# Making the attention values of batches 1 to 3 inside the unrolled loop, and a reordered expert tail

## The edit

The values of batch 0 alone are made before the loop, their low part by VectorE in place of GpSimd. Those of batches 1 to 3 are made in the last iteration of the batch before: ScalarE writes the high part over the buffer of parity 0, GpSimd subtracts for the low part and then clears that batch's accumulator rows, and a transfer inside SBUF copies both parts to the buffer of parity 1. The stores to and loads from DRAM are gone, the clearing is split in four, and the attention loop is fully unrolled on TensorE, ScalarE and VectorE. GpSimd's first subtraction on the attention weights waits for the last low transposes. Behind the loop the down weights wait for the fourth gather, and the roots stand behind the gather of their step. Returned rows lie in DRAM so that each partition's blocks are next to each other, and the end has five groups (4, 4, 4, 4 and 2 blocks) in place of four (4, 4, 6 and 4).

```diff
-ROOT_BEFORE_STEP = {0: 1, 1: 2, 2: 3, 4: 4, 5: 5, 6: 6, 10: 7, 12: 8}
+ROOT_IN_STEP = {0: 1, 1: 2, 2: 3, 3: 4, 4: 5, 5: 6, 9: 7, 11: 8}
...
-END = tuple(slice(n, m) for n, m in zip((SPLIT, 18, 22, 28), (18, 22, 28, NT)))
+END = tuple(slice(n, m) for n, m in zip((SPLIT, 18, 22, 26, 30), (18, 22, 26, 30, NT)))
...
-        def each_iteration(eng, iteration, end=ITERS):
-            iteration(0, 0)
-            with eng.Fori(1, IPB) as it:
-                iteration(it, 1)
-            for it in range(IPB, ROW_LAST):
-                iteration(it, it)
-            with eng.Fori(ROW_LAST, end) as it:
-                iteration(it, ROW_LAST)
-            for it in range(end, ITERS):
-                iteration(it, it)
+        def each_iteration(iteration):
+            for it in range(ITERS):
+                iteration(it, it)
...
-            def store_rows_of_x(b):
-                sp.wait_ge(xn_hi_ready, b + 1)
-                sp.wait_ge(xn_lo_ready, b + 1)
-                for part, rows_part in enumerate((xn_hi, xn_lo)):
-                    sp.dma_start(xn_dram[b, part], rows_part[b].bitcast(F32)).then_inc(parts_stored[b], 16)
...
+            def copy_values():
+                for val in (val_hi, val_lo):
+                    sp.dma_start(val[1][:].bitcast(F32), val[0][:].bitcast(F32)).then_inc(val_loaded[1], 16)
...
-                    if new_batch:
-                        if par == 0:
-                            sp.wait_ge(parts_stored[new_batch], NVAL)
-                        need(sp, pv_done, 16 * (it - 1) + 8 * par + 8)
-                        load_values(new_batch, par)
+                    if new_batch and par == 1:
+                        sp.wait_ge(xn_hi_ready, new_batch + 1)
+                        sp.wait_ge(xn_lo_ready, new_batch + 1)
+                        sp.wait_ge(pv_done, 16 * it)
+                        copy_values()
...
-            sp.wait_ge(rows_loaded[0], 16)
+            sp.wait_ge(rows_loaded[UNROLL - 1], 16)
             load_down(slice(0, 8))
...
+            def returned(i):
+                return back_dram[i][0:TOPK * SIZE[i] * P, :].rearrange("(p n) c -> p n c", p=P)
...
-                    sp.dma_start(back[k][:, n, :], back_dram[phase][choices, :].rearrange("(n p) c -> p n c", p=P)).then_inc(back_loaded[i], 16)
+                    first = k * SIZE[1] + n.start - SPLIT
+                    sp.dma_start(back[k][:, n, :], returned(1)[:, first:first + n.stop - n.start, :]).then_inc(back_loaded[i], 16)
...
+            def clear_acc(b):
+                pool.memset(acc[:, b * TB:(b + 1) * TB, :], 0.0).then_inc(acc_cleared, 1)
+
             def low_rows(b):
+                rows = slice(b * TB, (b + 1) * TB)
                 pool.wait_ge(xn_hi_ready, b + 1)
-                pool.tensor_tensor(by_rows(xn_lo[b])[:, :, 0:ONES], xn[:, b * TB:(b + 1) * TB, 0:ONES],
-                                   by_rows(xn_hi[b])[:, :, 0:ONES], ALU.subtract).then_inc(xn_lo_ready, 1)
+                pool.tensor_tensor(val_lo[0][:, :, 0:ONES], xn[:, rows, 0:ONES], val_hi[0][:, :, 0:ONES], ALU.subtract
+                                   ).then_inc(xn_lo_ready, 1)
+                pool.wait_ge(xn_lo_ready, b + 1)
+                clear_acc(b)
...
             def fold_weights():
                 pool.wait_ge(w_loaded, 32)
+                pool.wait_ge(xt_lo_ready, NB)
                 pool.tensor_tensor(w_all[:], w_all[:], w_last, ALU.subtract).then_inc(w_less_last, 1)
-                pool.wait_ge(xn_lo_ready, NB)
-                pool.wait_ge(xt_psum, NB)
-                pool.memset(acc[:], 0.0).then_inc(const_ready, 1)
+                pool.wait_ge(xn_lo_ready, 1)
+                pool.wait_ge(xt_psum, 1)
+                clear_acc(0)
...
-            for b in range(NB):
-                low_rows(b)
             fold_weights()
...
+                if it % IPB == IPB - 1 and it < ITERS - 1:
+                    low_rows(it // IPB + 1)
...
             for j in range(-LOOK, NTILE + BEHIND):
-                if j in ROOT_BEFORE_STEP:
-                    i = ROOT_BEFORE_STEP[j]
-                    root(TAIL_ROOTS[i], NB + i)
...
                     pool.indirect_dma_start(rows[n % UNROLL], None, zn_dram[int(n >= TILES[0])][:],
                                             bass.IndirectOffsetOnAxis(token_of[:, n:n + 1], 0)).then_inc(rows_loaded[n % UNROLL], 16)
+                if j in ROOT_IN_STEP:
+                    i = ROOT_IN_STEP[j]
+                    root(TAIL_ROOTS[i], NB + i)
...
-                    elif low >= IPB:
-                        pe.wait_ge(val_loaded[par], NVAL * (it // IPB))
+                    else:
+                        pe.wait_ge(xn_hi_ready, it // IPB + 1)
+                        pe.wait_ge(xn_lo_ready, it // IPB + 1)
...
-                act.activation(by_rows(xn_hi[b])[:, :, 0:ONES], xn[:, b * TB:(b + 1) * TB, 0:ONES], ACT.Copy
+                act.activation(val_hi[0][:, :, 0:ONES], xn[:, b * TB:(b + 1) * TB, 0:ONES], ACT.Copy
...
                 if b >= 2:
                     high_transposes(b - 1)
-                high_rows(b)
             high_transposes(NB - 1)
...
+                        if k == AHEAD + 1 and par == 1 and it % IPB == IPB - 1 and it < ITERS - 1:
+                            act.wait_ge(pv_done, 16 * it + GROUPS)
+                            high_rows(it // IPB + 1)
...
+            low_rows()
             low_transposes(NB - 1)
...
-                    if low == 0 and slot == GROUPS + 1:
-
-                        dve.wait_ge(const_ready, ACC_CLEARED)
+                    if it % IPB == 0 and slot == GROUPS + 1:
+
+                        dve.wait_ge(acc_cleared, it // IPB + 1)
```

More of the change, by code:

```diff
@@ L76 @@
 BIG = 3.0e38
-CONSTS = 18 + PACKED
+CONSTS = 17 + PACKED
 WINDOW = 4
@@ L84 @@
 GU_END = GU_FIRST + NGU // 2
-ACC_CLEARED = 7
+CONSTS_LATER = 6
 ACT_UNITS = 3
@@ L121, in sem @@
             return ctx.enter_context(nc.semaphore(name))
-        xn_dram = dram("xn_dram", [NB, 2, P, TB * C])
         zn_dram = [dram(f"zn_dram{i}", [SIZE[i] * P, C]) for i in range(PHASES)]
@@ L208, in build @@
         xt_hi, xt_lo = ([halves(xt[b][part]) for b in range(NB)] for part in range(2))
-        xn_hi = [val_halves(val_hi[0]), e_hi[RING - 2][:, 0:2, :], e_hi[RING - 1][:, 0:2, :], val_halves(val_hi[1])]
-        xn_lo = [val_halves(val_lo[0]), e_hi[RING - 2][:, 2:4, :], e_hi[RING - 1][:, 2:4, :], val_halves(val_lo[1])]
         xn = acc
@@ L309, in build @@
         xn_lo_ready = sem("xn_lo_ready")
-        parts_stored = [sem(f"parts_stored{b}") for b in range(NB)]
+        acc_cleared = sem("acc_cleared")
         stack_loaded = [sem(f"stack_loaded{i}") for i in range(2)]
@@ L398, in blk @@
             return t[:, bass.ds(n, 1), :].rearrange("p a c -> p (a c)")
-        def each_iteration(eng, iteration, end=ITERS):
-            iteration(0, 0)
-            with eng.Fori(1, IPB) as it:
-                iteration(it, 1)
-            for it in range(IPB, ROW_LAST):
-                iteration(it, it)
-            with eng.Fori(ROW_LAST, end) as it:
-                iteration(it, ROW_LAST)
-            for it in range(end, ITERS):
-                iteration(it, it)
-        def staging_free(eng, k):
-            if k in (RING - 2, RING - 1):
-                eng.wait_ge(parts_stored[k - RING + 3], NVAL)
+        def each_iteration(iteration):
+            for it in range(ITERS):
+                iteration(it, it)
         def item(it, low, lag):
@@ L482, in load_stacks @@
                                          xt[b][part][first:first + 2 * HS, :].bitcast(F32)).then_inc(stack_loaded[par], 16)
-            def load_values(b, par):
-                for part, val in enumerate((val_hi, val_lo)):
-                    sp.dma_start(val[par][:].rearrange("p n c -> p (n c)").bitcast(F32), xn_dram[b, part]).then_inc(val_loaded[par], 16)
+            def copy_values():
+                for val in (val_hi, val_lo):
+                    sp.dma_start(val[1][:].bitcast(F32), val[0][:].bitcast(F32)).then_inc(val_loaded[1], 16)
             sp.wait_ge(xt_hi_ready, 1)
@@ L491, in _ @@
             load_stacks(0, 1)
-            for b in (1, 2, 3):
-                store_rows_of_x(b)
-            sp.wait_ge(parts_stored[NB - 1], NVAL)
+            sp.wait_ge(xn_hi_ready, 1)
             sp.wait_ge(xn_lo_ready, 1)
-            for val in (val_hi, val_lo):
-                sp.dma_start(val[1][:].bitcast(F32), val[0][:].bitcast(F32)).then_inc(val_loaded[1], 16)
+            copy_values()
             def store_rows(m):
@@ L582, in _ @@
             for k in range(TOPK):
-                sp.dma_start(back_first[k][:], back_dram[0][k * SPLIT * P:(k + 1) * SPLIT * P, :].rearrange("(n p) c -> p n c", p=P)
+                sp.dma_start(back_first[k][:], returned(0)[:, k * SPLIT:(k + 1) * SPLIT, :]
                              ).then_inc(first_back_loaded, 16)
@@ L594, in _ @@
                 for k in range(TOPK):
-                    phase = int(n.start >= SPLIT)
```

(70 more changed lines are left out.)

## The computation

```python
x = layernorm(L0_attn_x)                       # (4, 1024, 128)
y = x.reshape(b, t, 16, 8).transpose(0, 2, 1, 3)
attn = softmax(einsum('bhtk,bhsk->bhts', y, y) / sqrt(8))
o = einsum('bhts,bsc->bhtc', attn, x)          # values: all 128 channels of the normalised rows
x = x0 + layernorm(o.transpose(0, 2, 1, 3).reshape(b, t, 16 * 128) @ weight)
...
h = z + layer_norm(z) @ attn_w.T               # z = layernorm(x)
t = layer_norm(h).reshape(-1, 128)
comb = softmax of the two largest of t @ gate_w.T, per token
out = sum over experts e: comb[:, e] * (silu(t @ gate_proj[e].T) * (t @ up_proj[e].T)) @ down_proj[e].T
x = x + layernorm(h + out)
```

## The kernel as it stood

| what | value |
|---|---|
| time, median of 3 runs | 1317.92 us (1316.63 to 1318.43) |
| profiled execution, its own time | 1318.0 us |
| its span in the trace | 1316.2 us |
| busy share PE / DVE / ACT / POOL | 94% / 85% / 84% / 26% |
| PE busy in 600 to 930 us (inside the loop) | 330.00 of 330 us |
| PE busy in 35 to 65 us (start of the loop) | 21.61 of 30 us |
| PE busy in 1000 to 1100 us (end of the loop, start of the tail) | 91.77 of 100 us |
| PE busy in 1290 to 1316 us (end groups) | 0.00 of 26 us |

### One profiled run, no edit

How to read it: one execution, slowest core, us unless ns; L and a number is a source line. 1 busy time by engine, 2 the same in 40 slices (tenths; PEclk the granted TensorE clock), 3 DMA queues, 4 the chain that set the end, 5 groups by cost and what they waited for, 6 DMA issues and landing times.

```text
span 1316.2 us, 22098 instructions
## 1 busy us (share of the span) xinstructions
PE 1242.2 (94%) x6901; PEld 968.8 (74%) x6901; DVE 1118.8 (85%) x2098; ACT 1104.4 (84%) x1006; POOL 345.1 (26%) x399
## 2 busy tenths in 40 slices
PE   2699999999999999999999999999999899999990
PEld 2477777777777777777777777777777688888880
DVE  6888888889999999999999999999999876846655
ACT  4899999999999999999899999999999465666664
POOL 6500000000202111111111111000035377577763
PEclk9999999999999999999999999999999999999996
DMA  7422211232222224331414143221212612131224
GB/s 180 152 41 41 38 32 32 56 73 41 57 57 57 60 57 99 82 76 40 86 39 95 30 106 85 55 37 33 37 33 101 234 31 73 37 105 53 59 54 114
DMA packets 54044, 91.00 MB, mean 69 GB/s; under 512 B 12816, under 2 KB 33424, under 8 KB 52816
## 3 DMA queue, kind: packets, MB, share of 16 engines
q1 hardware_dynamic: 48976, 79.80, 26.3%
q0 software_dynamic: 4992, 10.23, 2.9%
HBM read 34.54 MB, written 20.84 MB: 42 GB/s over the span
## 4 chain that ended last, share of the span: by engine, by line
PE 85%; DVE 6%; issue 2%; DMA 2%; POOL 1%; ACT 1%; SPq 0%; DVEq 0%; ACTq 0%
PE ps_acc L845 37%; PE ps_acc L852 17%; PE ps_acc L866 8%; PE ps_s L821 8%; PE ps_s L1064 6%; PE ps_acc L1044 5%; PE ps_acc L1034 2%; DMA rows<-zn_dram,token_of 1%; DVE e_lo L1597 1%; DVE e_hi L1585 1%; DVE acc L1275 1%; PE ps_acc L887 1%; PE ps_acc L1074 1%; DVE stats L1265 1%; ACT e_full L1161 1%
## 5 line engine op out<-in xcount | busy, mean ns | idle before, releaser
L1597 DVE TENSOR_TENSOR e_lo<-e_full,e_hi 128x2048 fp32r<-128x2048 f32 x256 | 592.4, 2314 | 59.7 <-ACT e_hi L1169 55.3
L1161 ACT ACTIVATE e_full<-ps_s 128x2048 f32<-128x2048 f32 x256 | 481.9, 1882 | 70.3 <-PE ps_s L821 57.4
L845 PE MATMUL ps_acc<-e_hi,val_hi 128*128 128x512 f32 x1024 | 430.8, 421 | 0.0
L845 PE MATMUL ps_acc<-e_hi,val_lo 128*128 128x512 f32 x1024 | 403.0, 394 | 0.0
L1169 ACT ACTIVATE e_hi<-e_full 128x1536 fp32r<-128x1536 f32 x256 | 381.1, 1489 | 8.5
L852 PE MATMUL ps_acc<-e_lo,val_hi 128*128 128x512 f32 x1024 | 274.4, 390 | 0.0
L845 PEld LDWEIGHTS ps_acc<-e_hi,val_hi 128*128 128x128 f32 x1024 | 192.6, 188 | 91.6 <-issue 56.0
L852 PEld LDWEIGHTS ps_acc<-e_lo,val_hi 128*128 128x128 f32 x1024 | 192.5, 188 | 41.6
L845 PEld LDWEIGHTS ps_acc<-e_hi,val_lo 128*128 128x128 f32 x1024 | 193.3, 189 | 33.4
L1324 DVE SCALAR_TENSOR_TENSOR acc<-ps_acc,z_inv,acc 128x128 f32<-128x128 f32 (+1 forms) x512 | 143.8, 343 | 2.3
L690 POOL TENSOR_TENSOR var_res<-mv_res,eps_rows 128x2 f32<-128x2 f32 x24 | 5.0, 208 | 525.6 <-DVE mv_res L1339 525.6
(11 more groups left out here) (205 smaller groups left out, 1163.5 us busy)
## 6 DMA issues: line engine op xcount, KB each, us to landing
stack_l<-xt SPq DMA_DIRECT2D x256, 64.0 KB, 2.4
stack_r<-xt SPq DMA_DIRECT2D x256, 64.0 KB, 2.5
gu_chunk<-gu_w SPq DMA_DIRECT2D x16, 256.0 KB, 3.7
gu_dram<-gu_chunk_hi SPq DMA_DIRECT2D x16, 256.0 KB, 2.9
gu_dram<-gu_chunk_lo SPq DMA_DIRECT2D x16, 256.0 KB, 3.2
gu_hi<-gu_dram SPq DMA_DIRECT2D x4, 1024.0 KB, 4.9
gu_lo<-gu_dram SPq DMA_DIRECT2D x2, 2048.0 KB, 7.9
val_hi<-xn_dram SPq DMA_DIRECT2D x6, 512.0 KB, 3.5
```

The costliest lines, as they stand in the source:

```text
L845: pe.matmul(ps_acc[half][:, head, :], v[par][:, s, :], e_hi[k % RING][:, u, :], start=(i == 0 and head not in begun), stop=False)
L1161: act.activation(e_full[:, k % 2], ps_s[:], ACT.Exp, scale=SCALE).then_inc(exp_done, 1)
L1597: dve.tensor_tensor(lo[:], full, hi[:], ALU.subtract).then_inc(split_done, 1)
```

## Forecast, written ahead of the run

TensorE has no gap in the loop, so time can move only in three stretches where it waits: loop's start 6, tail's start 5, end 2, less 1 lost in the loop, 12 us in all. Predicted 1306 us, range 1300 to 1312.

## Measured

Run time stayed within half a per cent, down by 0.21%.

| | before | after |
|---|---|---|
| time, median | 1317.62 us (1316.63 to 1318.47) | 1315.34 us (1313.87 to 1316.71) |
| ratio after / before | | 0.9979, 95% interval 0.9970 to 0.9988 |
| profiled execution, its own time | 1318.0 us | 1316.07 us |
| its span | 1316.2 us | 1314.3 us |

The account below looks back on a forecast made before the run.

Parts of the forecast that it names:

- Loop's start: At the loop's start, GpSimd's low values and most clearing leave VectorE's way: about 4 us plus 2 us, 6 us won.
- The loop: In the loop, GpSimd's low values and clearing hold up VectorE three times, mostly absorbed by its lead: 1 us lost.
- Start of the tail, the down weights: At the tail's start, down weights loaded behind the fourth gather no longer load beside a gather on the chain: 3 us back.
- Start of the tail, the roots: At the tail's start, gathers no longer stand behind a root that waits for VectorE's statistics: 2 us won.
- The end: At the kernel's end, a last group of two blocks, smaller sums and contiguous loads, less the extra group's cost: 2 us won.

## Looking back

### Why the prediction was wrong in its size

The direction was right (0.93 for faster; 1317.62 us became 1315.34), the size was not: 12 us were forecast, 2.3 came, and the time lies above the range of 1300 to 1312. Of the forecast's gains only the one at the loop's start came, so the direction rests on that term alone. The main cause of the outcome: at the loop's start 5.0 us are won, because GpSimd no longer holds up VectorE; in the expert tail 3.0 us of them are given back, because four of the roots of the last layer norms now stand, in GpSimd's queue, ahead of scatters that were already due. The later down weights (3 us forecast) and the shorter end (2 us) gave nothing. With all eight roots at their old place the kernel took 1312.38 us.

**Loop's start: 6 us forecast, 5.0 measured; right, with a term a little too large.** It was to come from GpSimd's low values and clearing leaving VectorE's way. Four normalising instructions of VectorE went from 5.24 to 1.11 us and the first cast from 4.46 to 2.93 us. The last low transposes were done 3.5 us earlier, the first cast then gave 1.5 us, where 4 and 2 had been counted; the subtraction on the attention weights, which now starts later, and the quarter of the clearing behind it keep the cast at 2.93 us. With GpSimd's four subtractions and three clearings put back as useless work, the loop started 0.02 us from where it did before, though none of these values went through DRAM: GpSimd's work alone is enough to take this gain back. The match is closer than the parts of it, which were off by some 0.6 us each way. That the removed stores and ScalarE's removed high values gave nothing is read from the chain of waits of the kernel before, in which neither stands ahead of the first values product at 57.39 us; no run put them back alone. The Trainium skill, on the page "SBUF — State Buffer" in "Who interferes with whom", describes a pair of ports that VectorE and GpSimd share, held by one of them for a whole instruction. The trace with GpSimd's work put back agrees: two of the four instructions took 2.37 and 2.49 us and ended within 0.1 us of the end of a subtraction, the other two took 0.34 and 0.33 us; they did not merely run more slowly throughout.

**The loop: 1 us of loss forecast, none measured.** GpSimd's low values, its clearing and ScalarE's high values inside the loop were to stall TensorE at the three changes of batch. The loop's copies of the context stay 4.87 to 5.02 us ahead of before from the first to the last, but for two single ones at 4.70 and 4.73; TensorE has 330.00 us busy of 330 between 600 and 930 us. So the delay of the other engines does not reach TensorE, and the loop, unrolled, is no faster.

**Start of the tail, the down weights: 3 us forecast, none measured.** The step took a gather's 7.20 us on the chain of waits as time that a faster gather would give back. The gathers did land earlier, but VectorE was the next in line: it has to make the sums, statistics and residuals of the last rows between the tail's first steps, and from 1038 to 1050 us it had no time to give:

```profile
1038.00:1050.00 12.00, 7.16 (x31) 4.66 (x31) 11.62 (x45) 5.39 (x12) 7.57 (x9) 1.00 0.57 203
1050.00:1053.00 3.00, 2.33 (x11) 2.21 (x11) 1.87 (x9) 1.30 (x3) 2.13 (x3) 0.54 0.12 27
```

(length, busy time of TensorE, its weight loads, VectorE, ScalarE and GpSimd, granted clock, DMA share, GB/s.) VectorE is busy 11.62 of 12 us. The trace of before showed the bound already: from the issue of that gather at 1043.04 us to 1051.48 us VectorE stood idle only once for longer than 0.1 us, for 1.09 us:

```profile
1051.48 0.29 DVE L1795 TENSOR_TENSOR rows_lo<-rows_t,rows_hi 128x128 fp32r<-128x128 f32 x1 [1.09 <-ACT rows_hi L1223]
```

The first result came 4.97 us ahead of before, the lead the tail had started with, and 5.05 us with the down weights loaded after the first gather again, where the kernel took 1315.99 us, within the spread of the changed kernel. The later load leaves no slack: the transfer takes 8.5 us from its issue at 1041.87 us, and the first product with these weights starts at 1050.70 us, 0.33 us behind its landing; with roots 5 to 8 at their old place TensorE waited 1.14 us for it.

**Start of the tail, the roots: 2 us forecast to be won, 3.0 lost. This step failed most.** It read the new place as "behind the gather", and so as a gather that no longer waits. That holds for the first three roots, whose gathers came up to 5.2 us earlier than the rest of the kernel did, and brought nothing, for the reason above. From the fifth root on, a step of GpSimd's queue also issues a scatter. The old place, ahead of the gather of the next step, was behind that scatter; the new one is ahead of it. A root waits there for VectorE's statistics, the scatter of results that are long ready waits behind it, and the gather behind both:

```profile
1080.03 0.20 POOL L602 TENSOR_TENSOR var<-mv,eps_rows 128x6 f32<-128x6 f32 x1 [3.70 <-DVE mv L1252]
...
1086.21 0.33 PE L1058 MATMUL ps_acc<-ident,rows 128*128 128x128 f32 x1 [0.75 <-DMA rows<-zn_dram,token_of]
...
1094.68 0.33 PE L1058 MATMUL ps_acc<-ident,rows 128*128 128x128 f32 x1 [1.42 <-DMA rows<-zn_dram,token_of]
```

GpSimd stands idle for 3.70 us at one root (1.80 us at the same root before), and TensorE then waits for two gathers that it had not waited for before. From the result of tile 1 to that of tile 12 its waits for gathers add up to 3.55 us in four places; before there was one, of 0.60 us. The second took 4.96 us to land, issued 0.09 us ahead of the store of the last rows; before, that gather went out 0.55 us ahead of it and TensorE did not wait. VectorE also waited for result buffers that a late scatter still held (1.25 us at tile 5). From the result of tile 1 to that of tile 12 the changed kernel needs 41.95 us, before 38.96 us; with only roots 5 to 8 behind their scatters again 39.34 us, with all eight 39.17 us. In the eight traced kernels, the three with the new place need 41.95 to 43.02 us there, the five with the old one 38.96 to 39.82 us.

**The end: 2 us forecast, nothing measured (0.04 us, within the rounding of the spans).** Smaller last groups and contiguous loads were to shorten it. The first load did come earlier (3.02 us on the chain, 3.48 before). But from that load on the chain of waits is nearly all VectorE's in either kernel, the fifth group puts one more residual add of GpSimd ahead of the last root (1305.26 to 1306.52 us on the chain), and two further ones beside the last two normalising instructions, which take 2.50 us where a half of 3.56 had been counted. With four groups and the contiguous loads the way from the last result to the end was 29.11 us, with five 29.63, both with the old place of the roots; before, with four groups and the old loads, it was 29.62. So the loads gave about 0.5 us, and the fifth group took it back.

**What stays open: 1 to 2 us at the tail's first results.** From the loop's end to tile 1 the traces need 19.91 to 22.05 us with nearly the same work. What goes with it is TensorE's granted clock at its first eight products with the down weights. In four traces these fell to the lower level (1.2 of 2.4 GHz) and took 1.9 to 2.1 us, and tile 1 came 21.29 to 22.05 us behind the loop's end; in the other four they took 1.1 to 1.2 us, and tile 1 came after 19.91 to 20.85 us. In the changed kernel the clock was 0.54 from 1050 to 1053 us, after TensorE had been busy 1.51 us of the 3 before. With all roots back it was 1.00 there, after 0.82 us busy of 3; in that trace the clock had been low earlier (0.69 and 0.74 from 1041 to 1047 us), in the stretch in which VectorE has no time to give. The order of the tail's work does not decide it alone: a second kernel with all roots back, with four end groups, had the late one again (0.57), and one with the changed kernel's tail and three useless subtractions at the start had none (1.00 from 1035 to 1062 us). What does decide it was not settled.

The two kernels in which the roots were put back, at 1312.38 us with all eight and 1314.18 us with roots 5 to 8, differ in their traces by 2.14 us ahead of tile 1 and by 0.17 us from there to tile 12. So the roots' cost is best read from the stretch of tiles 1 to 12 (2.6 us with four roots undone, 2.8 with eight), and the medians bound it by 1.2 and 3.0 us.

### What to carry to other kernels

When an instruction that waits is moved in a queue, look at everything that it moves ahead of, not only at what it moves behind: here a scatter whose data were ready paid for it. A transfer on the chain of waits is worth what the next engine in line can use of it, and that engine's idle time in the stretch is the bound to read first. Work on GpSimd beside VectorE's critical stretch can cost nearly its full length there (here 4.13 us beside two subtractions of 4.65 us), so its removal may be worth more than its place off the chain suggests.

### What was not expected of the hardware

A clearing by GpSimd, which reads nothing from memory, held up a cast of VectorE as a subtraction did: the cast of 512 columns takes 0.42 us alone and took 4.46 us until a clearing of 4096 columns was through. The lower clock of TensorE came and went at the start of the tail within one and the same order of the tail's work, and the first results moved with it: 19.91 against 21.60 us with all roots back, 19.93 against 21.29 us with the changed kernel's tail. How far the runs of one kernel spread does not follow from it: 0.8 us in the kernel with 19.91 us, 1.8 to 4.5 us in the others, and the 4.5 us belong to the kernel whose trace has no low clock there.
